# Quartered loads, single mask loads and couples of units on three engines in the tail of a transformer layer

## The diff under test

The 2 MB token loads are four loads of 512 KB with a semaphore each. The w2 tiles load in quarters of 256 KB; those of the first two tiles of the tail are put one behind every third w1 tile from the ninth on. Of the tail's masks only one is loaded ahead of each w2 tile. In the tail's norm POOL centres columns 2048 to 4095 and scales the last 1024. The first-layer units are treated in couples of 1024 columns in three buffers; in every second couple POOL and VectorE do the rounding to 10 bits instead of ScalarE and VectorE.

```diff
@@ -202,7 +202,9 @@
             sp.wait_ge(S["norm_p"], 2 * (g - NX + 1))
-        sp.dma_start(out=t["xb"][g % NX], in_=t["x_g"][g]).then_inc(S[f"l_x{g % NX}"], 16)
+        for j in range(4):
+            part = slice(j * D, (j + 1) * D)
+            sp.dma_start(out=t["xb"][g % NX][:, part], in_=t["x_g"][g][:, part]).then_inc(S[f"l_x{g % NX}{j}"], 16)
         if g == 0:
@@ -255,11 +257,14 @@
-    def load_w2(fs, u):
+    def load_w2(fs, u, parts=(0, 1, 2, 3)):
         n = fs * NU2 + u
-        if n >= W2R:
+        if n >= W2R and parts[0] == 0:
             sp.wait_ge(S["ffn"], (n - W2R) // NU2 * NU + NU1 + (n - W2R) % NU2 + 1)
-        sp.dma_start(out=t["w2t"][n % W2R], in_=t["w2q"][u]).then_inc(S[f"l_w2{n % W2R}"], 16)
+        for c in parts:
+            part = slice(c * 1024, (c + 1) * 1024)
+            sp.dma_start(out=t["w2t"][n % W2R][:, part], in_=t["w2q"][u][:, part]
+                         ).then_inc(S[f"l_w2{n % W2R}"], 16)
@@ -326,13 +331,13 @@
         load_w1(fs, u)
-        if u in (12, 20):
-            load_w2(fs, u // 8 - 1)
-    for u in range(W2R):
+        if u >= 8 and u % 3 == 2:
+            c = u // 3 - 2
+            load_w2(fs, c // 4, (c % 4,))
+    for u in range(NU2):
         load_mask(fs, u)
-    for u in range(W2R, NU2):
-        load_w2(fs, u)
-        load_mask(fs, u)
+        if u + W2R < NU2:
+            load_w2(fs, u + W2R)
@@ -396,6 +401,28 @@
                             store_y(fs, u - NU1)
+    fs = NS - 1
+    r = t["resid"][fs % 2]
+    m2, r2 = (x.unsqueeze(1).to_broadcast([128, 2, SW]) for x in (t["m2"], t["r2"]))
+    cx = [x.rearrange("p (c q) -> p c q", c=2, q=SW) for x in t["cx"]]
+    g.wait_ge(S["qk"], NPAIR * NKT)
+    g.wait_ge(S["auxev"], AUX["sum", fs, 0] + 1)
+    for i in range(2):
+        g.tensor_tensor(cx[i], r[:, (2 + i) * 2 * SW:(3 + i) * 2 * SW].rearrange("p (c q) -> p c q", c=2, q=SW),
+                        m2, ALU.subtract).then_inc(S["cen"], 1)
+    g.wait_ge(S["cen"], 2)
+    g.wait_ge(S["rstd2"], fs + 1)
+    g.tensor_tensor(cx[1], cx[1], r2, ALU.mult).then_inc(S["t_x3"], 1)
+    for w in range(1, NU1 // 2, 2):
+        h, z = t["thw"][w % 3], t["tzw"][w % 3]
+        y = t["tyw"][w % 3]
+        g.wait_ge(S["auxev"], AUX[fs, 2 * w + 1] + 1)
+        if w > 2:
+            g.wait_ge(S["hq"], fs * NU1 + 2 * (w - 2))
+        g.tensor_scalar(y, h, R11_K, None, ALU.mult).then_inc(S["t_w"], 1)
+        g.wait_ge(S["t_w"], w // 2 + 1)
+        g.wait_ge(S["t_zo"], w // 2 + 1)
+        g.tensor_tensor(h, z, y, ALU.subtract).then_inc(S["t_qo"], 1)
     for u in range(NU2 - LATE, NU2):
@@ -428,8 +455,8 @@
         par = g % 2
-        v.wait_ge(S[f"l_x{g % NX}"], 16 * (g // NX + 1))
         for j in range(4):
+            v.wait_ge(S[f"l_x{g % NX}{j}"], 16 * (g // NX + 1))
             for h in range(2):
@@ -630,21 +657,23 @@
+    X = t["thw"][0:2] + t["cx"]
     def centred(c):
-        if c >= 2:
-            v.wait_ge(S["xq"], fs * NP + 2 * (c - 1))
         own(v.tensor_tensor(wide(t["thw"][c % 2]), wide(r[:, c * 2 * SW:(c + 1) * 2 * SW]), both(t["m2"]), ALU.subtract))
     def scaled(c):
-        x = wide(t["thw"][c % 2])
-        done(own.n)
+        x = wide(X[c])
+        if c == 2:
+            v.wait_ge(S["cen"], 1)
+        else:
+            done(own.n)
         v.tensor_tensor(x, x, both(t["r2"]), ALU.mult).then_inc(S["t_x"], 1)
...
         b = c % 2
-        v.wait_ge(S["t_x"], c + 1)
         v.wait_ge(S["t_ax"], c + 1)
-        rounded(t["thw"][b], t["tyw"][b], t["tzw"][b], t["xq"][:, c * 2 * SW:(c + 1) * 2 * SW], R4_K, R4_C
+        rounded(X[c], t["tyw"][b], t["tzw"][b], t["xq"][:, c * 2 * SW:(c + 1) * 2 * SW], R4_K, R4_C
                 ).then_inc(S["xq"], 2)
@@ -654,24 +683,26 @@
         normed(c)
-        if c + 2 < NP // 2:
-            centred(c + 2)
-            scaled(c + 2)
-    def hidden11(u):
-        h, z = t["th"][u % NT], t["tz"][u % NT]
-        v.wait_ge(S["t_z"], u + 1)
-        v.scalar_tensor_tensor(h, h, -R11_K, z, ALU.mult, ALU.add).then_inc(S["t_q"], 1)
-    for u in range(2):
-        hidden11(u)
-    for u in range(NU1):
-        b = u % NT
-        v.wait_ge(S["t_y"], u + 1)
-        rounded(t["th"][b], t["ty"][b], t["tz"][b], t["hq"][:, u * SW:(u + 1) * SW], R4_K, R4_C
-                ).then_inc(S["hq"], 1)
-        if u + 2 < NU1:
-            hidden11(u + 2)
+        if c == 0:
+            scaled(2)
+    def stage11(w):
+        h, z = t["thw"][w % 3], t["tzw"][w % 3]
+        if w % 2:
+            v.wait_ge(S["auxev"], AUX[fs, 2 * w + 1] + 1)
+            v.tensor_scalar(z, h, R11_K + 1.0, None, ALU.mult).then_inc(S["t_zo"], 1)
+        else:
+            v.wait_ge(S["t_z"], w // 2 + 1)
+            v.scalar_tensor_tensor(h, h, -R11_K, z, ALU.mult, ALU.add).then_inc(S["t_q"], 1)
+    stage11(0)
+    for w in range(NU1 // 2):
+        if w + 1 < NU1 // 2:
+            stage11(w + 1)
+        v.wait_ge(S["t_y"], w + 1)
+        rounded(t["thw"][w % 3], t["tyw"][w % 3], t["tzw"][w % 3], t["hq"][:, w * 2 * SW:(w + 1) * 2 * SW],
+                R4_K, R4_C).then_inc(S["hq"], 2)
     for u in range(NU2 - LATE, NU2):
@@ -735,30 +766,35 @@
     for c in range(NP // 2):
-        a.wait_ge(S["t_x"], c + 1)
+        if c < 3:
+            a.wait_ge(S["t_x"], c + 1)
+        else:
+            a.wait_ge(S["t_x3"], 1)
         if c >= 2:
             a.wait_ge(S["xq"], fs * NP + 2 * (c - 1))
-        a.activation(t["tyw"][c % 2], t["thw"][c % 2], AF.Abs, scale=R4_K).then_inc(S["t_ax"], 1)
-    def relu(u):
-        b = u % NT
-        a.wait_ge(S["ffn"], fs * NU + u + 1)
-        if u < NT:
+        a.activation(t["tyw"][c % 2], (t["thw"][0:2] + t["cx"])[c], AF.Abs, scale=R4_K).then_inc(S["t_ax"], 1)
+    def relu(w):
+        h = t["thw"][w % 3]
+        if w < 3:
             a.wait_ge(S["xq"], (fs + 1) * NP)
         else:
-            a.wait_ge(S["hq"], fs * NU1 + u - NT + 1)
-        a.activation(t["th"][b], t["aux"][BANK[fs, u]], AF.Relu, bias=t["b1q"][:, u:u + 1], scale=1.0
-                     ).then_inc(S["auxev"], 1)
-        a.wait_ge(S["auxev"], a0 + u + 1)
-        a.activation(t["tz"][b], t["th"][b], AF.Copy, scale=R11_K + 1.0).then_inc(S["t_z"], 1)
-    for u in range(2):
-        relu(u)
-    for u in range(NU1):
-        if u + 2 < NU1:
-            relu(u + 2)
-        a.wait_ge(S["t_q"], u + 1)
-        a.activation(t["ty"][u % NT], t["th"][u % NT], AF.Copy, scale=R4_K).then_inc(S["t_y"], 1)
+            a.wait_ge(S["hq"], fs * NU1 + 2 * (w - 2))
+        for u in (2 * w, 2 * w + 1):
+            a.wait_ge(S["ffn"], fs * NU + u + 1)
+            a.activation(h[:, u % 2 * SW:(u % 2 + 1) * SW], t["aux"][BANK[fs, u]], AF.Relu,
+                         bias=t["b1q"][:, u:u + 1], scale=1.0).then_inc(S["auxev"], 1)
+        if w % 2 == 0:
+            a.wait_ge(S["auxev"], a0 + 2 * w + 2)
+            a.activation(t["tzw"][w % 3], h, AF.Copy, scale=R11_K + 1.0).then_inc(S["t_z"], 1)
+    relu(0)
+    for w in range(NU1 // 2):
+        if w + 1 < NU1 // 2:
+            relu(w + 1)
+        a.wait_ge(S["t_qo" if w % 2 else "t_q"], w // 2 + 1)
+        a.activation(t["tyw"][w % 3], t["thw"][w % 3], AF.Copy, scale=R4_K).then_inc(S["t_y"], 1)
     for u in range(NU2):
@@ -895,7 +931,7 @@
             if k == 0:
-                te.wait_ge(S[f"l_w2{n % W2R}"], 16 * (n // W2R + 1))
+                te.wait_ge(S[f"l_w2{n % W2R}"], 64 * (n // W2R + 1))
             if u == NU1:
@@ -1028,6 +1064,9 @@
                 t[name] = [x[:, h * SW:(h + 1) * SW] for x in t[name + "w"] for h in range(2)]
+            t["cx"] = two("cx", [128, 2 * SW], F32, stack=own)
+            t["thw"].append(t["cx"][0])
+            t["tyw"].append(t["cx"][1])
         t["kb"] = [sb("kb0", [128, T], BF16)]
@@ -1072,6 +1111,8 @@
         sb("gap", [128, 7 * (VT - T) - 2 * (VT - T) + 16], BF16)
+        with contextlib.ExitStack() as own:
+            t["tzw"].append(sb("tz2", [128, 2 * SW], F32, own))
         t["e"] = two("e", [128, 2 * SW], BF16, NE)
@@ -1088,12 +1129,12 @@
                  "wq", "masked", "yout",
-                 "square", "t_x", "t_ax", "t_z", "t_q", "t_y", "t_ao"]
+                 "square", "t_x", "t_x3", "cen", "t_zo", "t_qo", "t_w", "t_ax", "t_z", "t_q", "t_y", "t_ao"]
         for i in range(2):
...
         names += [f"l_w1{i}" for i in range(W1R)]
-        names += [f"l_x{i}" for i in range(NX)]
+        names += [f"l_x{i}{j}" for i in range(NX) for j in range(4)]
         S = {n: es.enter_context(nc.semaphore(n)) for n in names}
         with nc.Block() as blk:
```

## The program it belongs to

```python
def _L0_attn_ref(x):                      # x: (2, 8192, 1024), after a layer norm
    xh = x.reshape(B, T, 16, 64)
    x_centered = xh - jnp.mean(xh, axis=1, keepdims=True)
    corr = jnp.einsum('bthd,bThd->bhtT', x_centered, x_centered)
    corr = jax.nn.softmax(corr, axis=-1)
    return jnp.einsum('bhtT,bThd->bthd', corr, xh).reshape(B, T, D)

def _L0_ffn_ref(x, w1, b1, w2, b2):       # q(v, e, m): round v to a float of e exponent, m mantissa bits
    h = q(jnp.einsum('bsd,hd->bsh', q(x, 4, 3), q(w1, 4, 3)) + q(b1, 4, 3), 5, 10)
    h = jax.nn.relu(h)
    y = q(jnp.einsum('bsh,dh->bsd', q(h, 4, 3), q(w2, 4, 3)) + q(b2, 4, 3), 5, 10)
    keep = jax.random.bernoulli(jax.random.key(42), 0.8, y.shape)
    return jnp.where(keep, y / 0.8, jnp.zeros_like(y))

x = x + _L0_attn_ref(_layernorm(x, axis=-1))
x = x + _L0_ffn_ref(_layernorm(x, axis=-1), w1, b1, w2, b2)
```

## The kernel as it stood

| | |
|---|---|
| time, median of 3 | 2226.86 us (2226.03 to 2227.38) |
| profiled execution, its own time | 2222.16 us |
| its span, slowest core | 2220.6 us |
| PE / ACT / DVE / POOL busy | 1985.1 / 2020.4 / 1180.8 / 222.5 us |
| all cores | 2212.3 to 2220.6 us |

### Profiler output for the unedited kernel

One profiled execution on the slowest core, in us unless ns is written; L12 is line 12 of the kernel. 1 busy time (PEld: TensorE's weight loads), 2 busy tenths in 40 slices (PEclk: granted clock), 3 DMA queues, 4 the chain that ended last, 5 costly groups with the idle time before them and its releaser, 6 DMA issues.

```text
span 2220.6 us, 64643 instructions; the slowest of 8 cores (2212.3 to 2220.6 us)
## 1 busy us (share of the span) xinstructions
PE 1985.1 (89%) x23700; PEld 1071.6 (48%) x23700; DVE 1180.8 (53%) x1665; ACT 2020.4 (91%) x2253; POOL 222.5 (10%) x257
## 2 busy tenths in 40 slices
PE   1268888888889999999999999999999999999777
PEld 1235555554445555555555555555555555555333
DVE  5767777777656565211285564111465553112783
ACT  3479999999999999999999999999999999998561
POOL 3421111111100000000000000000000000000000
PEclk9999999999999999999999999999999999999898
DMA  8947666677744443344444343544443332432234
GB/s 270 326 147 218 188 175 183 184 196 196 210 140 121 116 114 104 100 129 130 125 128 111 112 116 93 135 134 122 123 129 110 109 112 84 126 110 68 85 105 165
DMA packets 126684, 313.62 MB, mean 141 GB/s; under 512 B 15280, under 2 KB 19376, under 8 KB 120240
## 3 DMA queue, kind: packets, MB, share of 16 engines
q1 hardware_dynamic: 117936, 282.19, 44.7%
q0 software_dynamic: 8448, 27.30, 3.7%
HBM read 250.45 MB, written 58.99 MB: 139 GB/s over the span
## 4 chain that ended last, share of the span: by engine, by line
PE 52%; ACT 28%; issue 7%; DVE 6%; DMA 5%; ACTq 1%; SPq 0%; DVEq 0%; POOL 0%; POOLq 0%
ACT e L731 27%; PE sc L802 18%; PE aux L902 17%; PE nv L837 16%; DMA xb<-x_tok 3%; DVE st L434 1%; DVE att L477 1%; PE aux L866 1%; DMA w2q<-wo 1%; DMA w1t<-w1q 1%; DVE tz L630 1%; ACT vall L711 1%; ACTq L730 1%; DMA b2q<-b2f 0%; DMA kb<-Kd 0%
## 5 line engine op out<-in xcount | busy, mean ns | idle before, releaser
L731 ACT ACTIVATE e<-sc 128x1024 bf16<-128x1024 f32 x2048 | 1889.2, 1099 | 21.1 <-PE sc L802 17.2
L802 PE MATMUL sc<-kb 64*128 64x512 bf16 x4096 | 804.8, 382 | 84.6 <-ACT e L731 66.9
L837 PEld LDWEIGHTS nv<-vb,e 128*128 128x128 bf16 x12800 | 533.1, 98 | 294.1 <-issue 208.5
L837 PE MATMUL nv<-vb,e 128*128 128x65 bf16 x12800 | 657.4, 194 | 4.5 <-DVE att L477 3.9
L802 PEld LDWEIGHTS sc<-kb 64*128 64x128 bf16 x4096 | 242.6, 92 | 361.1 <-issue 321.4
L902 PE MATMUL aux<-xq,w1t 128*128 128x512 bf16 x1024 | 352.5, 388 | 17.5 <-DVE xq L631 9.8
L902 PE MATMUL aux<-hq,w2t 128*128 128x512 bf16 x960 | 324.1, 385 | 10.7 <-DMA w2t<-w2q 9.0
L837 PE MATMUL nv<-vall,e 128*128 128x65 bf16 x3584 | 185.3, 195 | 3.0 <-issue 1.7
L553 DVE TENSOR_SCALAR ta<-aux,b2q 128x512 f32<-128x512 f32 x22 | 16.5, 751 | 296.0 <-PE aux L902 295.7
L531 DVE TENSOR_SCALAR ta<-aux,b1q 128x512 f32<-128x512 f32 x96 | 72.0, 750 | 187.5 <-PE aux L902 185.9
L837 PEld LDWEIGHTS nv<-vall,e 128*128 128x128 bf16 x3584 | 142.9, 98 | 53.2 <-issue 53.2
(11 more groups left out here) (98 smaller groups left out, 1148.2 us busy)
## 6 DMA issues: line engine op xcount, KB each, us to landing
kb<-Kd SPq DMA_DIRECT2D x192, 256.0 KB, 3.5
vb<-Vd SPq DMA_DIRECT2D x175, 260.0 KB, 3.0
xb<-x_tok SPq DMA_DIRECT2D x16, 2048.0 KB, 11.6
wl<-w_piece SPq DMA_DIRECT2D x64, 512.0 KB, 4.8
w1t<-w1q SPq DMA_DIRECT2D x128, 256.0 KB, 3.1
w2t<-w2q SPq DMA_DIRECT2D x32, 1024.0 KB, 6.1
Kd<-kb SPq DMA_DIRECT2D x64, 256.0 KB, 6.4
Vd<-vall SPq DMA_DIRECT2D x49, 260.0 KB, 5.8
```

The lines of the kernel that those rows point to most:

```text
L731: a.activation(t["e"][k % NE], t["sc"][k % 2], AF.Exp, bias=t["shift"], scale=1.0).then_inc(S["exp"], 1)
L802: ins = te.matmul(t["sc"][k % 2][:, h * SW:(h + 1) * SW], kb[rows, kt * 128:(kt + 1) * 128], kb[rows, s * SW:(s + 1) * SW], start=True, st ...
L837: ins = te.matmul(t["nv"][h][:, q, :], e[:, h * SW + q * 128:h * SW + (q + 1) * 128], vb[:, 1 + j * VC + h * HD:1 + j * VC + (h + 1) * HD] ...
```

## Expected

The prediction took PE to bind the first layer and, after the third w2 tile, the rest to the end. Savings of 3.6 + 4 + 6.5 + 5.5, about 20 us, gave 2207 us, between 2199 and 2217 us.

## On the chip

The edit cost 0.66% of the run time.

| | before | after |
|---|---|---|
| time, median of 7 | 2225.00 us | 2239.14 us |
| ratio, 95% interval | | 1.0066 [1.0051, 1.0080] |
| profiled execution, its own time | 2222.16 us | 2237.60 us |
| its span, slowest core | 2220.6 us | 2235.9 us |
| all cores | 2212.3 to 2220.6 us | 2226.9 to 2235.9 us |

The change makes the kernel slower by 0.66%, about 15 us. In some executions of every kernel a part of the cores is granted a lower clock (down to 0.82 of full speed) and takes some per cent longer, which the ratios leave out for the most part; "at full clock" means executions in which no core was.

What follows compares the result with a forecast made beforehand.

Steps and rivals of the forecast that it cites:

- POOL adds a subtraction of 2.7 us and a multiplication of 1.2 us for every four units: First layer of the tail: POOL's added work, about 2.7 us and 1.2 us per four units, was said to fit.
- VectorE needs 6.9 us for four units and PE 7.7, so PE binds: First layer of the tail: VectorE drops from 8.3 to 6.9 us; units and last rounding take 69 us, not 76.
- The spread w2 quarters: First layer of the tail: spreading them removes most of the 7 us that PE waits for w1.
- The norm saves 4 us: Last norm: VectorE gives up two centrings and one scaling, so PE starts its free run about 4 us sooner.
- Quarters leave only the last two statistics behind the last load: Token load at the start: two of eight statistics remain behind the last load, saving 3.6 us; loads hardly end sooner.
- One mask instead of two ahead of each w2 tile: Behind the first layer: third w2 tile issued after the first late output; PE resumes some 5.3 us sooner, summed as 5.5.
- The way to slower: First layer and norm: POOL and VectorE serialize, costing 11 us and 4 us, ending near 2232 us; slower had chance 0.05.

## Review

### Why the prediction was wrong

The main cause of the slowdown: POOL's new operations held up VectorE's where both read tiles in SBUF; POOL's subtraction and VectorE's operation beside it ran one after the other, not side by side. Of the 15.3 us that the slowest core lost, 10.4 lie in the 32 first-layer units and 1.4 in the norm. With POOL's operations on the couples cut to 8 columns and nothing else changed, the kernel took 0.9980 of the time before instead of 1.0066, 19 us less, and the stretch of the units 67.3 us instead of 86.95.

The Trainium skill, "SBUF — State Buffer", section "Who interferes with whom", states that a VectorE instruction with two SBUF inputs contends with a POOL instruction that reads SBUF, and not with one that only writes. The runs agree on both: VectorE's wide operation with two inputs had means of 2250 and 2660 ns beside POOL's readings and 1225 ns beside POOL's memsets. The Trainium skill, "SBUF — State Buffer", section "SBUF: two separate sides", states that the one that starts first holds the shared ports for its whole instruction and the other blocks fully. The trace agrees for the subtraction, where VectorE's operation ended 1.08 us after POOL's. It does not for the multiplication, during whose 3.26 us a VectorE operation of 1.87 us, with two inputs, began and ended.

- **POOL adds a subtraction of 2.7 us and a multiplication of 1.2 us for every four units, and that fits beside VectorE's work.** This is the step that failed. It compared POOL's work with POOL's own free time and put what it costs VectorE at nothing. The price of the subtraction came from a mean of 1351 ns for an addition of 512 columns between attention pairs, most of which ran without a VectorE operation beside them (median 1267 ns). In the tail VectorE executes almost without a pause. There POOL's two operations took 3.1 and 3.2 us, 6.3 us together instead of 3.9, and lengthened three of VectorE's: by 1.95, 0.64 and 0.6 us for four units, so that some 6.7 us became the 9.86 us of the cycle.
- **VectorE needs 6.9 us for four units and PE 7.7, so PE binds, and the stage of the 32 units takes 69 us instead of 76.** The count of operations was right, and with POOL's operations cut to 8 columns it is what happens: 67.3 us, four units in 7.33 us. At their full width VectorE bound, and the stage took 87 us.
- **The spread w2 quarters take away most of the 7 us that PE waits for w1 tiles.** This step was right: PE waited 0.6 us for them with POOL's operations cut to 8 columns.
- **The norm saves 4 us, since VectorE gives up two centrings and one scaling.** The same step failed here. The centrings that it kept took 3042 ns each instead of about 1220, as POOL centred at the same time, one scaling took about 3.2 us beside POOL's, and the norm took 1.4 us more. With the norm's POOL work taken out as well it took 22.6 us again.
- **Quarters leave only the last two statistics behind the last load, 3.6 us less, and the loads hardly end sooner.** The first half came: behind the last load the statistics took 1.28 us instead of 4.86. The second failed: the loads end later by more than that. The mean rate fell from 327 to 309 GB/s, and the last of the constants on which the first statistics wait was issued at 5.0 us instead of 2.4, behind four token loads. The slowest core ended the sums of its last norm 6.7 us later; with whole token loads put back, 1.0 us later, and the kernel took 1.0054 of the time before. The forecast took the DMA engines as full and their rate as given, but the rate depends on how the loads are cut. The Trainium skill, "DMA: Bandwidth & Descriptors", section "Rules for kernel authors", asks for 128 partitions and at least 1 MiB a DMA for full bandwidth; the 512 KB quarters at 309 GB/s against 327 agree with it in direction.
- **One mask instead of two ahead of each w2 tile brings the third tile 5.5 us sooner.** The mechanism was right, the term too large. From the first late output to PE's restart it took 13.2 us instead of 16.5, so 3.3 us were saved; the mask ahead of it is issued 5.0 us after the first late output starts instead of 9.9, as forecast, but the four quarters take 1.8 us to issue where the whole tile took 0.4, and land 6.3 us after the last issue begins.
- **The way to slower.** POOL and VectorE in series, 10.8 us for four units, 11 us more in the stage and 4 in the norm, was named and priced, at 2232 us. It happened: 9.86 us and 10.4 us, with 1.4 in the norm. Its 2232 us still counted on a gain of 3.6 us at the start, where 6.7 were lost, and on 5.5 at the third w2 tile, where 3.3 were saved. Its chance of 0.05 was the error of judgement. The rows read ahead of the forecast showed no wide operations of both engines at the same time, but the trace of the kernel before had them (start us, us):

```profile
556.51 1.22 DVE L415 SCALAR_TENSOR_TENSOR ta<-wl 128x1024 f32<-128x1024 f32 x1
556.80 2.04 POOL L371 TENSOR_TENSOR accs<-accs,resid 128x512 f32<-128x512 f32 x1 [8.48 <-DVE resid L490]
...
559.50 1.87 DVE L421 SCALAR_TENSOR_TENSOR tb<-ta,wl 128x1024 f32<-128x1024 f32 x1
560.43 2.07 POOL L374 TENSOR_TENSOR accq<-accq,psq 128x512 f32<-128x512 f32 x1
561.48 2.11 DVE L422 SCALAR_TENSOR_TENSOR wo<-ta,tb 128x1024 bf16<-128x1024 f32 x1
```

POOL's addition took 2.04 us beside VectorE where its median is 1.27, and VectorE's operations 1.87 and 2.11 us where they take 1.22. The mean of 1351 ns hid this.

### What to carry to other kernels

Before work goes to POOL, ask what VectorE executes at that moment, not how much time POOL has. Where VectorE is at its limit and its operations read two SBUF tiles, most of the time that POOL's reading operations take alone is to be added to VectorE's sum (3.2 us here; an estimate of POOL's time alone, from twice 1267 and 1188 ns, is 3.7); the ten-per-cent-busy POOL of the page before was no free engine here. A price for POOL is good only from a row in which VectorE was working in the same way, and the slowest of a group tells more of this than its mean.

A transfer bound by the DMA engines should not be cut for an earlier first piece without its rate being asked anew, and the small loads on which the first instruction waits belong ahead of the big ones: put there, they brought the last statistic 3.2 us sooner in the trace, though the time (1.0057 against 1.0066) does not show it.

### What the runs showed of the hardware beyond that

- Statistics on VectorE with one input are not touched by POOL: beside the 1188 ns POOL operations of the first 120 us all 128 of them took between 673 and 697 ns on every core. One input alone is no protection, though: the scaling by 8193, with one input, took 1.28 us beside POOL's multiplication where it takes 0.69.
- Token loads of 32 partitions with 16 KB each moved 226 GB/s with the DMA engines wholly busy, those of 128 partitions 309 GB/s with 4 KB and 326 GB/s with 16 KB each.
- Whether the lower rate of the 4 KB pieces comes from the size of the packets or from the number of issues was not settled: the kernel with quarters by rows, meant to tell it, changed the number of partitions of a load as well.
